# A four-row decoder layer on one core: keys and values of the cross-attention made within the self-attention, and the stage between the attentions taken tile by tile

## The diff under test

Keys, values and key variances of all four batch rows move out of the middle stage into 88 of the 128 steps of the self-attention, 13 items for each 22 steps. An item's first half follows the first two score tiles of a step, its second half follows the second pair of shifted scores; its result takes one bank of the ring of three. VectorE adds the biases and makes the high parts of the keys; ScalarE squares, inverts the root and applies the affine; GpSimd scales and makes the low parts. The weights `wo` and `wq` and the first two attention rows are loaded and split into their parts before the self-attention ends. The middle stage keeps `wo`, `x1`, `turn`, `q`, `qvar`, with the order given tile by tile; the scaling of the queries moves from VectorE to GpSimd there, and the places where units of the cross-attention are taken in between are others. Waits of the cross-attention on the middle stage follow the new memory plan.

```diff
+        FIRST, SPAN = 26, 22
+        CONTEXT = [("k", 0), ("v", 0), ("kvar", 0), ("k", 1), ("v", 1), ("kvar", 1), ("k", 2), ("v", 2), ("kvar", 2),
+                   ("k", 3), ("v", 3), ("v", 4), ("kvar", 3)]
+        context = {FIRST + (i * SPAN) // len(CONTEXT): (m, i // len(CONTEXT), j)
+                   for i, (m, j) in enumerate(CONTEXT * B)}
+        context_step = {key: st for st, key in context.items()}
+        for st, key in context.items():
+            uses[st].insert(2, key)
...
+        squared_in = {context_step[key] + 1: key for key in context_step if key[0] == "k"}
+        normed_in = {context_step[key] + 2: key for key in context_step if key[0] == "kvar"}
+        split_in = {context_step[key] + 3: key for key in context_step if key[0] == "kvar"}
+        scaled_in = {context_step[key] + 1: key for key in context_step if key[0] == "kvar"}
+        c_split_in = {FIRST + SPAN * n - 2: n for n in range(B)}
...
+        LATE = [("a", 0, k) for k in range(EC)] + [("a", 1, k) for k in range(EC)] + [("wq", 0, k) for k in range(EC)]
+        WO_FROM = 20
+        late = {STEPS - 11 + n: key for n, key in enumerate(LATE)}
...
+        MID = [("wo", 0, n) for n in range(TT)]
+        for batch in range(B):
+            turn = [("turn", batch, k) for k in range(EC)]
+            q = [("q", batch, j) for j in range(EC)]
+            var = [(m, batch - 1, j) for m in ("qvar", "norm") for j in range(EC)] if batch else []
+            if batch < B - 1:
+                rows = [("wo", batch + 1, n) for n in range(TT)]
+                MID += [("a", batch + 2, k) for k in range(EC) if batch < 2]
+                MID += rows[:1] + [("x1", batch, 0)] + rows[1:3] + turn + var[:EC] + rows[3:] + var[EC:] + q
+            else:
+                MID += turn + var[:EC] + q[:2] + var[EC:] + q[2:]
+            if batch == B - 2:
+                at = len(MID) - EC + 1
+                MID.insert(at, ("x1", B - 1, 0))
+        MID += [(m, B - 1, j) for m in ("qvar", "norm") for j in range(EC)]
+        mid_keys = [key for key in MID if key[0] in ("wo", "turn", "q", "qvar")]
...
-        AHEAD = {("wo", B - 1, n): 1 for n in range(1, TT)}
-        AHEAD |= {(m, batch, j): 3 for m, batch in (("q", B - 2), ("q", B - 1)) for j in range(EC)}
+        AHEAD = {}
+        for m, batch, count in (("q", B - 2, 2), ("turn", B - 1, 1), ("qvar", B - 2, 1), ("q", B - 1, 3)):
+            AHEAD |= {(m, batch, j): count for j in range(EC)}
...
+                def score_bank(key):
                     i = use_at[key]
                     if i >= NS:
-                        pe.wait_ge(scores_read, i - NS + 1)
-                    bank = ps_s[i % NS]
+                        former = use_order[i - NS]
+                        if former[0] == "kvar":
+                            pe.wait_ge(head_log, heads_at["k", *former[1:]] + 1)
+                        else:
...
+                def of_context(key, half):
+                    m, batch, j = key
+                    if m == "kvar":
+                        if half:
+                            bank = score_bank(key)
+                            i = heads_at["k", batch, j]
+                            pe.wait_ge(heads_squared, i + 1)
+                            pe.matmul(bank[:, :], head_mean[:, :], head_squares(i), start=True, stop=True
+                                      ).then_inc(scores_ready, 1)
+                        return
+                    bank = ps_s[use_at[key] % NS] if half else score_bank(key)
+                    piece = lambda name, k: tuple(a[:, PIECES3.index((name, k)), :] for a in (w3_hi, w3_lo))
+                    if half == 0:
+                        pe.wait_ge(c_lo_done, CC * (batch + 1))
+                    if m == "k":
+                        cols = slice(j * P, (j + 1) * P)
+                        if batch == 0 and j == 0 and half == 0:
+                            pe.wait_ge(w3_lo_done, len(PIECES3))
+                        for name, a, z, k in ((("xwk", 0, MAIN, 0),), (("xwk", 0, MAIN, 1), ("xwk_dca", MAIN, S, 0),
+                                                                       ("xwk_dca", MAIN, S, 1)))[half]:
+                            mm = products_of_parts(pe, bank[:, a:z], tuple(w[:, cols] for w in piece(name, k)),
+                                                   (c_hi[:, k, a:z], c_lo[:, k, a:z]), k == 0, k == CC - 1)
+                    else:
+                        tile, name = (j, "xwv") if j < TT else (TT - 1, "xwv_dca")
+                        rows = slice(tile * P, (tile + 1) * P)
+                        mm = products_of_parts(pe, bank[:, :], (c_hi[:, half, rows], c_lo[:, half, rows]), piece(name, half),
+                                               half == 0, half == CC - 1)
+                    if half:
+                        mm.then_inc(scores_ready, 1)
...
                             shifted(st, pair)
-                        for key in uses[st][2 * pair:2 * pair + 2]:
+                        if pair and st in context:
+                            of_context(context[st], 1)
+                        for key in scores[st][2 * pair:2 * pair + 2]:
                             run(key)
+                        if pair == 0 and st in context:
+                            of_context(context[st], 0)
                     if st in rms_of:
...
+                    if st in squared_in:
+                        square(*squared_in[st])
+                    if st == FIRST:
+                        act.wait_ge(eps_set, 2)
+                    if st in context and context[st][0] == "kvar":
+                        i = use_at[context[st]]
+                        act.wait_ge(scores_ready, i + 1)
+                        inverse_root("k", ps_s[i % NS][:, :], *context[st][1:])
+                    if st in normed_in:
+                        apply_affine("k", *normed_in[st][1:])
+                    if st in c_split_in:
+                        split_c(c_split_in[st])
...
+                    if st in late:
+                        upper(*late[st])
...
+                def scale_head(m, batch, j):
+                    i = heads_at[m, batch, j]
+                    pool.wait_ge(scale_done, i + 1)
+                    pool.tensor_tensor(head_tile(i), head_tile(i), head_squares(i), ALU.mult).then_inc(scaled_done, 1)
...
+                    if st in scaled_in:
+                        scale_head("k", *scaled_in[st][1:])
+                    if st in split_in:
+                        lower_head("k", *split_in[st][1:])
...
+                    if key[0] == "k":
+                        _, batch, j = key
+                        n = heads_at[key]
+                        former = former_head(CENTRED_AT, n)
+                        if former is not None:
+                            dve.wait_ge(head_lo, former + 1)
+                        tile = head_tile(n)
+                        dve.tensor_scalar(tile[:, 0:MAIN], bank[:, 0:MAIN], bias3[:, 1, j:j + 1], None, ALU.add)
+                        dve.tensor_scalar(tile[:, MAIN:S], bank[:, MAIN:S], bias3[:, 2, j:j + 1], None, ALU.add
+                                          ).then_inc(scores_read, 1)
+                    elif key[0] == "v":
+                        _, batch, j = key
+                        n = v_at[batch, j]
+                        if n >= 2:
+                            dve.wait_ge(cv_out[n % 2], DMA * (n // 2))
+                        row = v_raw[:, n % 2, :]
+                        if j < TT - 1:
+                            dve.tensor_tensor(row, bank[:, :], bv[:, 0, :], ALU.add).then_inc(scores_read, 1)
+                        else:
+                            side = j - TT + 1
+                            dve.scalar_tensor_tensor(row, bank[:, :], masks[:, side:side + 1], bv[:, 1 + side, :],
+                                                     ALU.mult, ALU.add).then_inc(scores_read, 1)
+                    elif key[0] == "scores":
...
+                        head_hi_part("k", *split_in[st][1:])
```

More of the change, by code:

```diff
@@ L339, in load_v @@
             else:
[L340 removed]
+                middle["self_done"](sp)
                 middle["values_stored"](sp, batch)
@@ L1217, in layer @@
         head_hi, head_lo = sem("head_hi"), sem("head_lo")
-        head_out, cv_done, cv_masked = [sem(f"head_out{n}") for n in range(RING)], sem("cv_done"), sem("cv_masked")
+        head_out = [sem(f"head_out{n}") for n in range(len(head_parts))]
         cv_out = [sem(f"cv_out{n}") for n in range(2)]
@@ L1295, in layer @@
+        MID += [(m, B - 1, j) for m in ("qvar", "norm") for j in range(EC)]
+        mid_keys = [key for key in MID if key[0] in ("wo", "turn", "q", "qvar")]
         mid_at = {key: i for i, key in enumerate(mid_keys)}
[L1297 to L1299 removed]
+        heads_at = {(m, batch, j): NK * n + EC * batch + j
+                    for n, m in enumerate("kq") for batch in range(B) for j in range(EC)}
@@ new lines, in layer, with head_tile, head_squares, former_head @@
```

(107 more changed lines are left out.)

518 lines of the change are left out of this document (252 added, 266 removed), and 3 rows, old and new, of the table MID.

## The computation

```python
x = _layernorm(x + self_attention(x))          # differential attention, 16 heads of 32
x = _layernorm(x + cross_attention(x, ctx))    # below
x = _layernorm(x + gated_ffn(x))

# cross_attention(x, y): y is the context (4, 512, 256), its last 16 rows are y_dca
k_dca = _ln(kv_dca[:, :, 0], kn_dca_w, kn_dca_b)
v_dca = kv_dca[:, :, 1]
q = _ln((x @ Wq + bq).reshape(b, s1, H, HD), qn_w, qn_b)
kv = concatenate([y_main @ Wk + bk, y_main @ Wv + bv], axis=-1)   # per head
k = _ln(kv[..., :HD], kn_w, kn_b)
v = kv[..., HD:]
out = (attn(q, k, v) + attn(q, k_dca, v_dca)) @ Wo + bo
```

## Baseline

| | before |
|---|---|
| median of 3 runs | 1481.84 us (1474.11 to 1484.28) |
| the profiled execution, its own time | 1486.76 us |
| its span in the trace | 1485.0 us |
| PE busy | 1342.8 us (90%) |
| DVE busy | 1012.5 us (68%) |
| ACT busy | 783.7 us (53%) |
| POOL busy | 690.7 us (47%) |

### One profiled run, no edit

The page is one execution under the profiler, slowest core; times in us unless marked ns, Lnnn a source line. Parts: engine busy times, 40 slices in busy tenths (PEclk is TensorE's granted clock), DMA queues, the critical chain, the costliest instruction groups (busy, mean ns, idle before and its releaser), DMA issues.

```text
span 1485.0 us, 20034 instructions
## 1 busy us (share of the span) xinstructions
PE 1342.8 (90%) x6891; PEld 779.3 (52%) x6891; DVE 1012.5 (68%) x1602; ACT 783.7 (53%) x1035; POOL 690.7 (47%) x345
## 2 busy tenths in 40 slices
PE   8989889888888888888999769999998989999996
PEld 6767433333333333336777645444442468888885
DVE  7666776777777778736575767788886685544343
ACT  4221455666666666655576365677775423232331
POOL 4333465676776757651121125566664736601011
PEclk9999988999999999999999887999999999999998
DMA  7464222223222222133554656779873337010100
GB/s 273 170 241 135 73 58 60 80 80 85 68 81 71 59 72 60 51 134 118 188 213 159 171 168 164 183 209 264 234 204 118 121 128 291 1 57 1 58 29 29
DMA packets 95277, 184.08 MB, mean 124 GB/s; under 512 B 15300, under 2 KB 17732, under 8 KB 94664
## 3 DMA queue, kind: packets, MB, share of 16 engines
q1 hardware_dynamic: 95176, 182.77, 39.1%
HBM read 113.24 MB, written 68.42 MB: 122 GB/s over the span
## 4 chain that ended last, share of the span: by engine, by line
PE 37%; issue 29%; DVE 13%; POOL 11%; ACT 6%; DMA 3%; SPq 0%; POOLq 0%; ACTq 0%; DVEq 0%
PE self_ps_o L1688 8%; PE self_ps_s L1640 6%; DVE self_neg_max L2098 6%; PE self_ps_t L91 5%; PE self_ps_s L91 4%; POOL cross_partial L841 4%; PE self_ps_t L1663 3%; PE self_ps_t L1673 2%; ACT self_probs L1856 2%; PE self_ps_t L1677 2%; PE self_ps_o L549 1%; POOL cross_out L848 1%; PE self_ps_o L91 1%; PE self_ps_s L520 1%; PE self_ps_t L1766 1%
## 5 line engine op out<-in xcount | busy, mean ns | idle before, releaser
L2098 DVE TENSOR_REDUCE self_neg_max<-self_ps_s 128x1 f32<-128x512 f32 x512 | 322.6, 682 | 117.5 <-PE self_ps_s L1640 117.5
L1856 ACT ACTIVATE self_probs<-self_ps_t 128x1024 f32<-128x1024 f32 x256 | 248.6, 1022 | 114.2 <-PE self_ps_t L1663 111.3
L2000 POOL TENSOR_TENSOR self_partial<-self_probs 128x1024 f32<-128x1024 f32 x64 | 156.8, 2469 | 160.4 <-ACT self_probs L1856 160.4
L1640 PE MATMUL self_ps_s<-self_k_stack,self_q_stack 48*128 48x512 f32 x512 | 176.7, 448 | 38.0 <-DVE self_neg_max L2098 31.0
L911 DVE TENSOR_REDUCE cross_minima<-self_ps_s 128x32 f32<-128x512 f32 x256 | 162.4, 680 | 23.5 <-PE self_ps_s L520 18.4
L1688 PE MATMUL self_ps_o<-self_probs,self_v 128*32 128x512 f32 x1024 | 143.4, 633 | 24.2 <-DVE self_first L2128 12.5
L2000 POOL TENSOR_TENSOR self_partial<-self_partial,self_probs 128x1024 f32<-128x1024 f32 x64 | 157.3, 2478 | 4.5 <-ACT self_probs L1856 3.3
L703 ACT ACTIVATE cross_probs<-self_ps_t 128x1024 f32<-128x1024 f32 x128 | 125.8, 1021 | 56.5 <-PE self_ps_t L543 54.9
L1640 PEld LDWEIGHTS self_ps_s<-self_k_stack,self_q_stack 48*128 48x128 f32 x512 | 77.8, 194 | 125.3 <-DVE self_neg_max L2098 114.6
L91 PE MATMUL self_ps_t<-f_y_hi,f_up_hi 128*128 128x512 f32 x352 | 137.4, 390 | 0.9 <-DVE f_y_lo L987 0.8
L91 PE MATMUL self_ps_t<-f_y_lo,f_up_hi 128*128 128x512 f32 x352 | 137.0, 389 | 0.0
(11 more groups left out here) (287 smaller groups left out, 2685.8 us busy)
## 6 DMA issues: line engine op xcount, KB each, us to landing
self_q_stack<-scratch_q SPq DMA_DIRECT2D x192, 64.0 KB, 2.2
self_k_stack<-scratch_k SPq DMA_DIRECT2D x192, 64.0 KB, 2.2
cross_q_stack<-scratch_cq SPq DMA_DIRECT2D x48, 256.0 KB, 4.9
cross_k_stack<-scratch_ck SPq DMA_DIRECT2D x48, 256.0 KB, 6.8
scratch_q<-parts SPq DMA_DIRECT2D x8, 1024.0 KB, 4.0
scratch_k<-parts SPq DMA_DIRECT2D x8, 1024.0 KB, 4.0
scratch_ck<-m_parts SPq DMA_DIRECT2D x16, 512.0 KB, 2.8
scratch_cq<-m_parts SPq DMA_DIRECT2D x16, 512.0 KB, 2.7
```

What stands on the lines that cost most here:

```text
L1640: pe.matmul(bank[:, :], q_stack[rows, h % SLOTS, pair, n * P:(n + 1) * P], k_stack[rows, h % SLOTS, pair, :], start=True, stop=True).then_ ...
L1856: act.activation(probs[:, st % PB, 2 * pair:2 * pair + 2, :], slot[:, :, :], ACT.Exp, scale=SCALE).then_inc(turn_read, 1)
L2000: pool.tensor_tensor(total, former if c == 1 else total, probs[:, st % PB, heads, :], ALU.add).then_inc(added, 1)
L2098: dve.tensor_reduce(neg_max[:, h % 2, col:col + 1], bank[:, :], AX_X, ALU.max, negate=True).then_inc(scores_read, 1)
```

## Expected

TensorE was taken to bound both stages: the middle shrinks by 70 us, the self-attention grows by 50, and 6 us come from the middle's finer order. The gain of about 26 us gives 1456 us, range 1430 to 1480.

## Measured

New time over old: 1.0295, so slower.

| | before | after |
|---|---|---|
| median | 1480.06 us (4 runs) | 1523.14 us (4 runs, 1518.49 to 1527.24) |
| ratio after to before | | 1.0295, 95% interval 1.0261 to 1.0329 |
| profiled execution: time, span | 1486.76, 1485.0 us | 1527.24, 1525.3 us |

What follows compares the result with a forecast made beforehand.

Steps and rivals of the forecast that it cites:

- Bound by TensorE in both stretches: Self-attention and middle: TensorE busy 86.39 and 92 us of 100; self-attention waits are short, at most 0.3 and 0.8 us.
- The self-attention can swallow 20 of 70 us and grows by 50: Self-attention: 52 steps with 0.55 us idle each fill at most 28 us, counted as 20; the stage grows by 50 us.
- The 0.6 us that the forecast took for a variance product: Moved variance products: 16 at some 0.6 us each, 10 us of TensorE's time leaving the middle.
- the price in a row of like matmuls, 2.04 us for a key: Moved key tiles: each occupies TensorE for 2.04 us, so 16 of them are 33 us.
- The middle shrinks by 70, and 6 more for its finer order: Middle: 33 us keys, 27 us values, 10 us variances leave; 6 us more for no initial splitting, less VectorE work, finer order.
- The strongest way to the other side: waits in program order, 0.8 us for each of 52 items, 1498 us: Self-attention: keys' chain between exponentials and partial sums, variance banks awaiting ScalarE's logarithm, add 42 us, ending at 1498 us.

## Afterwards

### Why the prediction was wrong

The forecast was 1456 us, 26 us faster than the 1481.8 us known then; measured were 1523.1 us, slower by 43 than the 1480.1 us beside it. In what follows, items are the key, value and variance products that moved, one to a step in 52 of the 88 steps from 26 to 113, and half clock is time for which TensorE was granted 1.2 GHz in place of 2.4.

**The main cause is a hold of VectorE by GpSimd, which stalls TensorE and costs it its clock.** Within the self-attention GpSimd adds probabilities in pieces of some 2.4 us. VectorE's operations whose large operands all lie in SBUF (the difference of a pair of heads, the high part of a context key) are held beside such a piece: the difference took 0.74 us alone and up to 2.94 us beside it, and each of the 15 that were lengthened ended 0.55 us after a GpSimd instruction, while VectorE's product that reads PSUM took 0.68 to 0.69 us throughout. In the kernel before, a difference that met an add began 1.7 to 2.05 us into it, near its end, and none took more than 1.2 us. In the changed kernel differences begin from 0.3 us into an add on, or just before a second add follows the first at once. In one timeline VectorE comes to it behind its new read of a value; no run takes such a delay away, so what shifts them is not shown. Row maxima stand behind the held operations in VectorE's order, TensorE waits for the maxima's bank, up to 3.2 us, and its granted clock falls to 1.2 GHz: half clock follows all five stalls of over 1 us behind a held operation, and in all of the self-attention it rose from 47.8 to 126.3 us. With GpSimd's adds cut to 32 of 512 columns the kernel took 1483.2 us in one run, so that 40 of the 43 us vanish; the same cut in the kernel before won 2 us. That cut also relieves GpSimd. With GpSimd's adds left whole, the difference left out and the high part made on ScalarE, the kernel took 1493.0 us; that relieves VectorE instead. Neither engine's load explains both. The Trainium skill, page "SBUF — State Buffer", section "Who interferes with whom", says that a VectorE instruction with two SBUF inputs contends with a GpSimd instruction that reads SBUF, and, of the ports that the two engines share, that whoever issues first has them for the whole instruction and the other is blocked; the trace agrees (a 0.74 us operation lasted 2.90 us, until 0.55 us after the end of GpSimd's add).

**Bound by TensorE in both stretches:** right, and not enough. The waits were added up as if only their sum counted. In the 88 steps their total on the row maxima hardly changed (19.7 us before, 20.8 after); their longest did, from 0.3 to 3.2 us, and behind the long ones stands half clock, 68.3 us in these steps where there were 10.2. The forecast has no term for stalls or clock, and this is the step that failed with the greatest weight: with the adds cut, the 88 steps took 419.3 us in place of 451.0. The hold is not all of it: of the 14 stalls of over 1 us (28.5 us) five (11.9 us) stand behind held operations, two (3.9 us) wait for GpSimd's low parts of the context, and four (8.3 us) come after step 114.

**"The self-attention can swallow 20 of 70 us and grows by 50":** wrong. It grew by 131 us, 112 of them in the 88 steps. Steps that ran wholly at full clock show the price of an item alone: a key adds 2.2 us, a value 1.15, a variance 0.9 to the mean step, 16 x 2.2 + 20 x 1.15 + 16 x 0.9 = 73 us; nothing was swallowed on balance. (The 0.6 us that the forecast took for a variance product stands in no row that it had.) Two things were missed. The idle time was spread over all steps at 0.55 us each, but half of it sat in the third step of a group of four, 1.1 us there and 0.3 to 0.4 us in each of the others: a key added 1.1 us in the third step and 3.1 us in the second. And the price in a row of like matmuls, 2.04 us for a key, isn't the price of two halves between other matmuls: with each item in one piece, on top of the operations taken out of the hold, the kernel took 1468.4 us in one run, 24.5 us less than in halves; about 16 us of this is the lower price of the items at full clock, which have two changes between kinds of matmul in place of four. Nearly all of the other 39 us of the 112 fall on the 17 steps touched by half clock.

**"The middle shrinks by 70, and 6 more for its finer order":** too small. From the last product of the self-attention to the 17th exponential of the cross-attention it took 171.6 us in place of 265.4, 94 us less: TensorE's busy time fell by 83 us (233.6 to 150.3) and its idle time by some 10. This side of the sum was exceeded by 18 us, which hid part of the miss on the other. The kernel without the two held operations and with each item in one piece (1468.4 us) ends 13 us below the one before (1481.5 us beside it), but it leaves out the heads' difference, up to 12 us of work, so that a kernel that computes everything would be faster is not shown.

**"The strongest way to the other side: waits in program order, 0.8 us for each of 52 items, 1498 us":** the direction came true, by another way. The wait that it names, for ScalarE's logarithm to free a bank, came to 4.4 us in all. What came instead was between VectorE and GpSimd, in few long pieces, with the clock on top.

**More work for TensorE is not what lowers its clock.** With each half of an item cut to one matmul, 238 matmuls fewer in the 88 steps, the kernel took 1531.9 us in one run and the clock in them fell further, from 0.92 to 0.82. The Trainium skill, page "TensorE: Matmul & The Clock Gate", section "What's actually happening", says that the clock is low by default and activity releases it; this run fits that, with less work and a lower clock. But the holds grew in it too: nine stalls (17.9 us) behind a held operation in place of five (11.9 us), so how much of the fall is owed to the missing matmuls is not shown.

**Outside the 88 steps.** In steps 0 to 25, which have no item, the difference was held too: they took 114.1 us in place of 105.3, and 105.0 and 108.3 in the two kernels with the difference left out. What remains open: some 10 us more between step 114 and the last product (65.1 us in place of 54.8), which stayed at 61 to 66 us in every variant of the changed kernel. ScalarE waits 6.1 us there for a load of the attention's rows, with an exponential behind it in its order, and half clock is 23.9 us there in place of 10.2; this was seen in the trace, and not undone.

### What to carry to other kernels

Before moving work into another stage, look for the step in which its idle time sits, and price the work at the place where it will stand, with the changes between kinds of matmul around it, not in a row of its own kind. Look at the longest wait that the new work can make for TensorE, not only at the sum: an operation of VectorE with both large operands in SBUF that slides into a long GpSimd instruction waits for its end, and whatever stands behind it waits too. A small delay on one engine may be enough for that slide (not tested alone here); keep such operations out of GpSimd's stretches, give them a PSUM operand, or put them on ScalarE.

### What the runs showed of the hardware

- A held operation of VectorE ends at a fixed time after the GpSimd instruction beside it: 0.55 us after for the difference of two 128x512 tiles in SBUF (all 15 lengthened ones; 0.74 us alone, up to 2.94), 0.28 to 0.29 us after for the high part of one tile (three; 0.41 us alone, up to 2.62). Products with an operand in PSUM kept their 0.68 to 0.69 us.
- Fewer matmuls made the kernel slower (one run): with 238 matmuls less in the 88 steps, half clock in the self-attention rose from 126.3 to 215.0 us and the time from 1523.1 to 1531.9 us. The stalls behind held operations grew as well, so the two are not separated.
- A hold half as long does not give half the time back: with GpSimd's adds in two halves the longest held operation fell from 2.94 to 1.78 us, and the kernel won 7 us where the narrow adds won 40.
- A change between kinds of matmul costs time: pairs of 48- and 50-row matmuls follow each other after 0.24 us; where such a pair stands beside a 128-row matmul, the later of the two starts 0.32 to 0.43 us on.
